# Routing in batches of four tiles inside the attention loop, one row copy per tile, shared rope factors, shared expert in the expert loop

### Which function is being tuned?

```
x = x + ga * linear_attention(layernorm(x) * (1 + ca) + sa)
h = layernorm(x) * (1 + cb) + sb
xn = rmsnorm(h, gamma1)
q, k, v = xn @ q_w + q_b, xn @ k_w + k_b, xn @ v_w + v_b    # 16 heads of 64
q, k = rope(q), rope(k)
attn = softmax(where(causal, q k' / 8, -inf))
attn_out = (attn v) @ o_w + o_b + xn
an = rmsnorm(attn_out, gamma2)
shared = gelu(an @ sh_w1 + sh_b1) @ sh_w2 + sh_b2
aff = softmax(an @ router_w + router_b)                     # 31 experts
gates = aff where among the 3 largest, else 0
routed = sum over e of gates[e] * (gelu(an @ re_w1[e] + re_b1[e]) @ re_w2[e] + re_b2[e])
out = x + gb * (shared + routed + an + attn_out)
```

### Which lines change?

- Routing works on batches of four tiles. For batches 0 to 5 each of its steps is put at the end of one unit of the attention loop (the unit's number modulo 8 selects the step); what is left of batch 5 and batches 6 and 7 follow the loop. Its small buffers lie in parts of the score tiles that the causal mask leaves unused.
- A normalised row is stored once per tile (`t_rows`). Before each choice's four writes GpSimd copies that choice's gate and slot into the rows' last two columns; it waits for the writes of the choice before.
- The rope factors are kept once for q and k; the -0.125 for q goes into q's weights and bias.
- GpSimd adds `an` to `attn_out`, which takes the place of two matmuls per tile in the shared expert; the shared expert's steps are spread over the expert loop.
- The tables of slots are made by float instead of bit operations.

The diff, cut to its core:

```diff
+        t_rows = sb("t_rows", [P, 2, TB, ROW])
+        t_ms = sb("t_ms", [P, TB])
+        spot = sb("spot", [P, NE + TOPK * TB + 2 + TOPK])
+        red = sb("red", [P, TB])
+        idx8 = sb("idx8", [P, TB, 8], U32)
+        gate_id = sb("gate_id", [P, 2, TOPK, TB, 2])
+        dest = sb("dest", [P, 2, TB * TOPK], U32)
...
+        logit = under(0, 2, 0, TB * NR).rearrange("p (t e) -> p t e", e=NR)
+        aff = under(0, 2, P, TB * NR).rearrange("p (t e) -> p t e", e=NR)
+        onehot = under(0, 3, 0, TB * TOPK * NR).rearrange("p (t k e) -> p t k e", k=TOPK, e=NR)
+        placed = under(1, 3, 0, TB * TOPK * NR).rearrange("p (t k e) -> p t k e", k=TOPK, e=NR)
+        place = under(1, 2, 0, TB * NE).rearrange("p (t e) -> p t e", e=NE)
+        chosen = under(1, 2, P, P // 2).bitcast(BF16).rearrange("p (t e) -> p t e", e=NE)
+        before_bf = under(1, 2, P + P // 2, P // 2).bitcast(BF16)
+        ones_bf = under(0, 1, 0, P // 2).bitcast(BF16)
...
-        rope = sb("rope", [P, 4, SEQ], where=wab)
+        rope = sb("rope", [P, 2, SEQ], where=wab)
...
-        rows3 = sb("rows3", [P, 2, TT * TOPK, ROW])
-        dest = sb("dest", [P, GROUPS, TT * TOPK], U32)
...
+        T_SQUARE, T_AN, T_TURN, T_LOGIT, T_EXP, T_SOFT, T_PICK, T_CHOOSE, T_RANK, T_SEND = (13, 14, 15, 16, 17, 18, 19, 20, 21, 22)
+
+        def batch_at(u, first):
+
+            b, r = divmod(u - first, PAIR)
+            return b if r == 0 and 0 <= b < NB and u < UNITS else None
...
+            def send(b, k):
+
+                if b == 0 and k == 0:
+                    pool.wait_ge(x_clear, 80)
+                pool.wait_ge(dest_ready, b + 1)
+                if k:
+                    pool.wait_ge(sent[b % 2], SENT * (b // 2) + 16 * TB * k)
+                nc.gpsimd.tensor_copy(t_rows[:, b % 2, :, D:ROW], gate_id[:, b % 2, k]).then_inc(cols_set, 1)
+                pool.wait_ge(cols_set, b * TOPK + (k + 1))
+                for t in range(TB):
+                    at = t * TOPK + k
+                    nc.gpsimd.indirect_dma_start(x_rows, bass.IndirectOffsetOnAxis(dest[:, b % 2, at:at + 1], 0),
+                                                 t_rows[:, b % 2, t, :], None).then_inc(sent[b % 2], 16)
+
+            def add_an(b):
+                pool.wait_ge(an_ready, b + 1)
+                ab = ao_all[:, b * TB:(b + 1) * TB, :]
+                nc.gpsimd.tensor_tensor(ab, ab, t_rows[:, b % 2, :, 0:D], ALU.add).then_inc(ao_plus, 1)
...
+                for k in range(TOPK):
+                    if batch_at(u - 1, T_SEND + k) is not None:
+                        send(batch_at(u - 1, T_SEND + k), k)
+                if batch_at(u - 1, T_TURN) is not None:
+                    add_an(batch_at(u - 1, T_TURN))
...
-            def send(g):
-                pool.wait_ge(x_clear, 80)
-                pool.wait_ge(copied3, g + 1)
-                pool.wait_ge(dest_ready, g + 1)
-                for n in range(TT * TOPK):
-                    nc.gpsimd.indirect_dma_start(x_rows, bass.IndirectOffsetOnAxis(dest[:, g, n:n + 1], 0),
-                                                 rows3[:, g % 2, n, :], None).then_inc(sent[g % 2], 16)
-
             phase_end(pool, t_done_all)
-            for g in range(GROUPS):
-                send(g)
+            for b in range(NB):
+                for k in range(TOPK):
+                    if b * PAIR + T_SEND + k + 1 >= UNITS:
+                        send(b, k)
+                if b * PAIR + T_TURN + 1 >= UNITS:
+                    add_an(b)
...
+            nc.scalar.activation(w_src[:, :, 0, :], w_src[:, :, 0, :], ACT.Copy, scale=-0.125).then_inc(w_split, 1)
...
+            def t_squares(b):
+                act.wait_ge(o_added, (b + 1) * PAIR)
+                if b:
+                    act.wait_ge(an_ready, b)
+                if b >= 2:
+                    act.wait_ge(sent[b % 2], SENT * (b // 2))
+                    act.wait_ge(anT_done, b - 1)
+                    act.wait_ge(ao_plus, b - 1)
+                for t in range(TB):
+                    m = nc.scalar.activation(t_rows[:, b % 2, t, 0:D], ao_all[:, b * TB + t, :], ACT.Square, accum_out=t_ms[:, t:t + 1])
+                m.then_inc(t_msd, 1)
+                act.wait_ge(t_msd, b + 1)
+                nc.scalar.activation(t_ms[:], t_ms[:], ACT.Sqrt, bias=eps_col, scale=1.0 / D).then_inc(t_rms, 1)
+
+            def save_an(b):
+                act.wait_ge(x_lo, b + 1)
+                act.wait_ge(anT_done, b + 1)
+                nc.scalar.activation(an_t[:, b, :], bank[int(b == NB - 1)][:], ACT.Copy).then_inc(anT_ready, 1)
+
+            def gate_exp(b):
+                act.wait_ge(lg_ready, b + 1)
+                nc.scalar.activation(logit, logit, ACT.Exp).then_inc(ex_ready, 1)
...
+                if batch_at(u, T_SQUARE) is not None:
+                    t_squares(batch_at(u, T_SQUARE))
+                if batch_at(u, T_TURN) is not None:
+                    save_an(batch_at(u, T_TURN))
+                if batch_at(u, T_EXP) is not None:
+                    gate_exp(batch_at(u, T_EXP))
...
-            def copy_rows(g):
-
-                if g >= 2:
-                    act.wait_ge(sent[g % 2], 16 * TT * TOPK * (g // 2))
-                nc.scalar.activation(rows3[:, g % 2].rearrange("p (t k) d -> p t k d", k=TOPK)[:, :, :, 0:D],
-                                     an[:, g % 2].unsqueeze(2).to_broadcast([P, TT, TOPK, D]), ACT.Copy).then_inc(copied3, 1)
...
+            t_squares(NB - 1)
+            gate_exp(NB - 2)
+            save_an(NB - 1)
+            gate_exp(NB - 1)
...
+            def shared_hidden(b):
+                act.wait_ge(gT_done, b + 1)
+                if b:
+                    act.wait_ge(sh_down, b)
+                nc.scalar.activation(gates_t[:], bank[7][0:NE, :], ACT.Copy).then_inc(gT_ready, 1)
                 act.wait_ge(sh_up, b + 1)
-                if b >= 2:
-                    act.wait_ge(sh_down, b - 1)
-                nc.scalar.activation(sh_hid[:, b % 2], bank[6 + b % 2][:], ACT.Gelu,
-                                     bias=cols[:, K_B1 + NR:K_B1 + NE]).then_inc(sh_act, 1)
+                nc.scalar.activation(sh_hid, bank[6][:], ACT.Gelu, bias=cols[:, K_B1 + NR:K_B1 + NE]).then_inc(sh_act, 1)
...
+            def turn_an(b, to):
+
+                pe.wait_ge(an_ready, b + 1)
+                if b:
+                    pe.wait_ge(rank_read, b * 2 if b < NB - 1 else b * 2 - 2)
+                for t in range(TB):
+                    m = nc.tensor.transpose(to[:, t * P:(t + 1) * P], t_rows[:, b % 2, t, 0:D], ident)
+                m.then_inc(anT_done, 1)
+
+            def logits(b, to):
+
+                pe.wait_ge(anT_ready, b + 1)
+                for t in range(TB):
+                    m = mm(to[:, t * NE:t * NE + NR], an_t[:, b, t * P:(t + 1) * P], wr[:])
+                m.then_inc(lg_done, 1)
+
+            def ranks(b, to):
+
+                pe.wait_ge(t_set, 1)
+                pe.wait_ge(chosen_ready, b + 1)
+                flat = chosen.rearrange("p t e -> p (t e)")
+                for s in range(TB):
+                    mm(to[:, s * NE:TB * NE], before_bf if s == 0 else ones_bf, flat[:, 0:(TB - s) * NE],
+                       start=s == 0, stop=False, skip_group_check=True)
+                for s in range(TB):
+                    m = mm(to[:, TB * NE:(TB + 1) * NE], ones_bf, flat[:, s * NE:(s + 1) * NE],
+                           start=False, stop=s == TB - 1, skip_group_check=True)
+                m.then_inc(rank_done, 1)
+
+            def routing(u):
+
+                for first, work_on in ((T_TURN, turn_an), (T_LOGIT, logits), (T_RANK, ranks)):
+                    b = batch_at(u, first)
+                    if b is not None:
+                        pe.wait_ge(q_saved, min(u + 3, UNITS))
+                        work_on(b, bank[0])
...
                 turn(u, 0)
+                routing(u)
                 if u + TB < UNITS:
                     project_v(u + TB)
...
+            b6 = NB - 2
+            logits(b6, bank[2])
+            turn_an(b6 + 1, bank[1])
+            ranks(b6, bank[3])
+            logits(b6 + 1, bank[4])
+            ranks(b6 + 1, bank[5])
...
             def shared_up(b):
-                if b >= 2:
-                    pe.wait_ge(sh_act, b - 1)
-                mm(bank[6 + b % 2][:], sh_w[:, 0, :], an_t[:, b, :]).then_inc(sh_up, 1)
-
-            def shared_down(b):
-
-                if b >= 2:
-                    pe.wait_ge(sh_link, b - 1)
+                if b:
+                    pe.wait_ge(sh_link, b * 2)
+                for t in range(TB):
+                    m = nc.tensor.transpose(bank[7][0:NE, t * P:(t + 1) * P], gates[b][:, t, :], ident)
+                m.then_inc(gT_done, 1)
+                if b:
+                    pe.wait_ge(sh_act, b)
+                mm(bank[6][:], sh_w[:, 0, :], an_t[:, b, :]).then_inc(sh_up, 1)
+
+            def shared_down(b, half):
+                pe.wait_ge(gT_ready, b + 1)
```

(214 more changed lines are left out.)

215 lines of the change are left out of this document (29 added, 186 removed).

### Where does the old version spend its time?

One profiled execution on the slowest core, in us unless ns is written; L12 is line 12 of the kernel. 1 busy time (PEld: TensorE's weight loads), 2 busy tenths in 40 slices (PEclk: granted clock), 3 DMA queues, 4 the chain that ended last, 5 costly groups with the idle time before them and its releaser, 6 DMA issues.

```text
span 1608.3 us, 31511 instructions
## 1 busy us (share of the span) xinstructions
PE 1232.3 (77%) x10500; PEld 859.2 (53%) x10500; DVE 1065.8 (66%) x2878; ACT 855.0 (53%) x2083; POOL 848.6 (53%) x694
## 2 busy tenths in 40 slices
PE   4776999999703999999999999999997334965650
PEld 2343666666502556666666666666665332765540
DVE  7764777777585877777778787777774543233325
ACT  3443444444322777778777777777774532022210
POOL 0227777888222645445454445454451377567774
PEclk7776999999856999999999999999999556988875
DMA  9999930000101222222222222322221011377746
GB/s 335 409 409 408 290 41 2 2 2 2 41 0 26 64 70 72 69 77 72 72 76 67 78 75 66 80 71 70 78 68 34 22 54 52 97 215 217 211 132 218
DMA packets 144552, 178.66 MB, mean 111 GB/s; under 512 B 23664, under 2 KB 106640, under 8 KB 144272
## 3 DMA queue, kind: packets, MB, share of 16 engines
q1 hardware_dynamic: 128016, 153.50, 31.1%
q0 software_dynamic: 7168, 14.79, 2.6%
q10 hardware_dynamic: 9216, 8.43, 1.8%
HBM read 59.37 MB, written 87.91 MB: 92 GB/s over the span
## 4 chain that ended last, share of the span: by engine, by line
SPq 21%; PE 21%; issue 14%; DVE 14%; DMA 14%; POOL 10%; ACT 5%; DVEq 0%; ACTq 0%; POOLq 0%
SPq L402 16%; PE bank L826 11%; DMA slab_k<-slab_k 8%; POOL y_rows L566 7%; PE pt_banks L826 5%; SPq L414 5%; DMA inv_rows<-rinv_t 5%; POOL x_rows L554 2%; PE bank L895 1%; PE bank L952 1%; DVE rinv_t L1502 1%; DVE sq_qkn L1393 1%; ACT spare L643 1%; DVE work L1381 1%; DVE kf L1381 1%
## 5 line engine op out<-in xcount | busy, mean ns | idle before, releaser
L530 POOL TENSOR_TENSOR slab_k<-slab_q 128x512 f32<-128x512 f32 x128 | 167.0, 1306 | 336.5 <-DVE slab_q L1474 336.5
L711 ACT ACTIVATE slab_v<-pt_banks 128x256 f32<-128x256 f32 (+3 forms) x256 | 180.6, 705 | 133.6 <-PE pt_banks L1060 133.6
L706 ACT ACTIVATE slab_q<-slab_q,low 128x128 f32<-128x128 f32 (+2 forms) x384 | 219.3, 573 | 8.3 <-DVE low L1488 8.3
L1474 DVE TENSOR_TENSOR slab_q<-slab_k,rope 128x1024 f32<-128x1024 f32 x128 | 173.6, 1359 | 68.3 <-DMA slab_k<-slab_k 68.2
L1488 DVE CUSTOM_DVE_ANT_0 slab_q<-bank,const 128x128 f32<-128x128 f32 (+2 forms) x384 | 180.0, 504 | 19.5 <-PE bank L826 18.9
L826 PE MATMUL bank<-k_hl,q_hl 64*128 64x256 f32 (+2 forms) x1152 | 151.4, 367 | 26.4 <-DVE low L1488 21.6
L1060 PE MATMUL pt_banks<-const,slab_q 128*128 128x128 f32 x1024 | 154.0, 283 | 15.4 <-ACT slab_v L711 15.4
L826 PE MATMUL bank<-slab_v,mod_store 128*64 128x512 f32 (+3 forms) x1024 | 152.0, 439 | 1.7 <-issue 1.7
L566 POOL DMA_INDIRECT y_rows<-slab_v,slab_q x128 | 123.0, 961 | 57.2 <-issue 38.1
L494 POOL TENSOR_SCALAR work<-work,small 128x512 f32<-128x512 f32 x64 | 127.8, 1997 | 45.2 <-ACT work L630 41.8
L1060 PEld LDWEIGHTS pt_banks<-const,slab_q 128*128 128x128 f32 x1024 | 108.7, 141 | 74.5 <-ACT slab_v L711 42.6
(11 more groups left out here) (284 smaller groups left out, 2660.5 us busy)
## 6 DMA issues: line engine op xcount, KB each, us to landing
x_rows<-slab_x SPq DMA_DIRECT2D x5, 13000.0 KB, 80.5
slab_k<-slab_k SPq DMA_DIRECT2D x512, 64.0 KB, 2.0
mod_store<-inv_rows SPq DMA_DIRECT2D x128, 128.0 KB
slab_q<-x_rows SPq DMA_DIRECT2D x128, 65.0 KB
w_in<-w_rows ACTq DMA_DIRECT2D x64, 128.5 KB
w_in<-w_rows SPq DMA_DIRECT2D x64, 128.5 KB
w_rows<-in_w SPq DMA_DIRECT2D x2, 2048.0 KB, 54.1
picks<-y_rows SPq DMA_DIRECT2D x4, 768.0 KB, 4.7
```

Of the source, the lines that this page charges most:

```text
L530: nc.gpsimd.tensor_tensor((q_rot, k_rot)[which][:, u % 2, :], part[:, 2 * which, :], part[:, 2 * which + 1, :], ALU.add).then_inc((q_ready ...
L706: nc.scalar.activation(pr, pr, ACT.Exp, bias=low[:, t, h:h + 1], scale=-1.0, accum_out=rsum[:, u % 2, t, h:h + 1]).then_inc(p_exp, 1)
L711: nc.scalar.activation(pt[:, :, 0:t + 1, t * P:(t + 1) * P], pt_banks[:, :, 0:(t + 1) * P].rearrange("p h (k q) -> p h k q", q=P), ACT.Cop ...
L1474: v.tensor_tensor(part[:, k, :], raw[:, k, :], rope[:, k, :], ALU.mult).then_inc((q_part, k_part)[which], 1)
```

### How fast was the old version?

| what | value |
|---|---|
| time, median of 3 runs | 1613.66 us (1610.90 to 1617.74) |
| profiled execution, its own time | 1610.14 us |
| its span | 1608.3 us |
| PE busy | 1232.3 us (77%) |
| DVE busy | 1065.8 us (66%) |
| ACT busy | 855.0 us (53%) |
| POOL busy | 848.6 us (53%) |

### What was predicted before the run?

The prediction took GpSimd's row writes to bound the stretch behind the attention loop. From 1613.7 us it took off 94 us gained there and added 57 us paid in the loop: 1577 us, range 1545 to 1618.

### Did it help?

The kernel now needs 3.6% less time.

| what | before | after |
|---|---|---|
| median | 1613.81 us (1610.90 to 1617.74, 4 runs) | 1558.82 us (1557.33 to 1560.98, 4 runs) |
| span of the profiled execution | 1608.3 us | 1559.2 us |
| first to last scaling of the context in the attention loop | 541.6 to 1237.6: 696.0 us | 545.3 to 1264.9: 719.7 us |
| from there to the first write of y | 175.4 us | 97.2 us |
| first write of y to the end | 195.3 us | 197.1 us |

After stands to before as 0.9641 (95% interval 0.9611 to 0.9671): 3.6% faster. By stretch, the 49.1 us between the two spans are -78.2 behind the loop, +23.7 in the loop, +1.8 in the expert loop and what follows, and +3.6 ahead of the loop. The last is within scatter: that first scaling came at 541.6 and 549.2 us in two executions whose code up to there is the same. Each stretch is read from one execution of each kernel.

The account below looks back on a forecast made before the run.

Parts of the forecast that it names:

- GpSimd bounds the stretch behind the loop: Behind the attention loop, 158 us of routing and shared expert are set by GpSimd's 96 row writes, 1.28 us each.
- The shared expert in the expert loop is nearly free: Shared expert's steps moved into the expert loop cost almost nothing, as GpSimd's writes of y are taken to set that loop.
- The first eight writes left behind the loop hide the routing of batch 6; 94 us are won: Behind the attention loop, 32 writes remain, the first eight covering batch 6's routing; 158 us become about 64, gain 94.
- The loop pays 57 us: Attention loop lengthens by 5 us for vector, 3 for ScalarE and 1.5 for GpSimd per batch, over six batches.
- one wait of 1.05 us per unit: In the attention loop, VectorE waits only 1.05 us for the swap before the rotation.
- The way to the other side: Writes and vector work stretch each other and the swap's transfers: loop pays 130 us, time 1650 us; slower given 0.12.
- a rotation of 1.82 us beside GpSimd's sum against one of 1.46 us: Two rotation times in the attention loop, 1.82 us beside GpSimd's sum and 1.46 another time, cited for possible mutual stretching.

### Why was the prediction right, and where two of its terms were not?

The forecast was 1577 us (1545 to 1618), faster; 1558.8 us was measured. The main cause of the gain is that 64 of 96 indirect row writes, which GpSimd issues one every 1.27 us, run inside the attention loop, where GpSimd was busy only 328 of 696 us; behind the loop 32 are left. With the writes alone put back behind the loop, the kernel took 1647.9 us, 2.0% (1.7 to 2.2) longer than the kernel before, and the stretch from the loop to the first write of y grew from 97.2 to 185.3 us. With the shared expert's new place alone in the kernel before, the time stayed (ratio 1.0002, 0.9966 to 1.0038).

- "GpSimd bounds the stretch behind the loop": right. In both kernels the expert loop's first write of y follows the last row write, by 19.5 us before and 20.2 after. The shared expert, 48 us of TensorE, lay beneath the writes in the kernel before: the chain of waits runs through its matmuls there, and yet, with its steps moved to the expert loop and the writes left, TensorE waits 48.09 us for the loaded rows instead, and nothing is gained.
- "The shared expert in the expert loop is nearly free": right. From the first write of y to the end it took 195.3 us before and 197.1 after. Its place matters only now that the writes are shorter: ahead of the expert loop it cost about 12 us with two sets of buffers (1576.4 against 1564.2), and about 48 with one set (1612.6), where most batches took 11.05 us at a granted clock of 0.53.
- "The first eight writes left behind the loop hide the routing of batch 6; 94 us are won": the step that failed. 78.2 us were won. The squares of batch 7 use batch 5's row buffer for their unused output, so ScalarE waits until those rows have landed, and in its queue batch 6's exponential stands behind them. GpSimd idled 15.1 us (1287.7 to 1302.8). With batch 6 put ahead of the squares that idle time was gone and the kernel took 1546.0 us, 12.8 less (about 15 by the ratios to the kernel before).
- "The loop pays 57 us": mis-sized, 23.7 us measured (24 to 28 in four other executions). The forecast put 48 us on vector and scalar work and 9 on the writes. With the writes taken out of the loop it still took 711.7 us, so the writes cost 8 to 13, about as forecast, and the rest of routing about 16 in place of 48. The forecast let every added microsecond beyond one wait of 1.05 us per unit lengthen the loop. But VectorE was idle 158.6 us in the loop (696.0 - 537.4), 2.5 us per unit in several waits, and the 67.6 us of added work went partly into them: its idle time fell to 114.6 us, the wait for the swapped halves from 68.3 to 25.1.
- What the 16 us are is not shown. The forecast priced VectorE, ScalarE and GpSimd and put nothing on TensorE, which was busy 653 of 696 us before and got routing's 124 matmuls; with the writes out of the loop its busy time was 16.7 us above that of the kernel before and its idle time about the same, so the 16 us may as well be TensorE's. And the chain of waits of the loop before lies to 77% in SyncE's queue and its transfers. No run takes routing's matmuls out alone.
- The two misses have opposite signs: 16 us too much gain, 33 too much cost. That the total came within 18 us is partly luck.
- The way to the other side, that the writes and the vector work stretch each other to 1650 us, did not come: the loop paid 23.7 us and not 130. Some stretching exists, though the writes are not its cause: see the last section. The forecast set a rotation of 1.82 us beside GpSimd's sum against one of 1.46 us, but both had a sum beside them: the sums end 0.73 us after the start of the first (999.97 + 1.28 against 1000.52) and 0.39 us after that of the second (1010.71 + 1.29 against 1011.61). The 66 rotations of that kernel with none beside them took 1.21 us on the mean.

ScalarE's table loads were priced at 1.28 us from the kernel before, and they are that here: the load at 1290.52 starts as the reads of the squares end (1289.23 + 1.28 = 1290.51), and as it ends the next activation starts at 1291.82. The Trainium skill, ScalarE: Activation LUTs, section What ACT_TABLE_LOAD costs, gives the same 1283 ns and adds a drain of about 1380 ns per switch; the trace agrees with the first and shows no room for the second.

### What carries over to other kernels?

A stage that one engine's issue rate bounds is shortened by moving that engine's work to where the engine idles; the work of other engines that lies beneath it gains nothing from being moved first, and must be moved with it to let the new end show. To price work put into a loop, look at every engine that the work touches and at the chain that sets the loop's turn; the one wait next to the place was a poor measure here (57 us forecast, 23.7 measured, with 158.6 us of idle VectorE to go into). After such a move, look at what an in-order queue puts ahead of the first remaining piece: a scratch output in a shared buffer held back a whole batch here.

### What was not expected of the hardware?

VectorE's cast of q's rotated half grew from 643 to 1078 ns on the mean, 28 us over the loop. Two of these casts with GpSimd's sums beside them, from the timeline of the kernel after:

```profile
963.56 1.27 POOL L545 TENSOR_TENSOR slab_k<-slab_q 128x512 f32<-128x512 f32 x1 [1.23 <-DVE slab_q L1520]
...
964.49 0.63 DVE L1525 CAST q_hl<-slab_k 128x512 fp32r<-128x512 f32 x1
965.04 0.41 DVE L1525 CAST k_hl<-slab_k 128x512 fp32r<-128x512 f32 x1
...
975.30 1.49 DVE L1525 CAST q_hl<-slab_k 128x512 fp32r<-128x512 f32 x1
...
973.85 2.65 POOL L545 TENSOR_TENSOR slab_k<-slab_q 128x512 f32<-128x512 f32 x2
```

Both casts end 0.3 us after GpSimd's sum: 965.12 after 963.56 + 1.27 = 964.83, and 976.79 after 973.85 + 2.65 = 976.50. The first meets the last 0.34 us of a sum and takes 0.63 us, the second starts 1.2 us ahead of a sum's end and takes 1.49. So do the rest: all 64 casts of q in the kernel before, and 63 of the 64 after, end 0.28 to 0.30 us after a sum that ran beside them, as if each waited for it to end. k's cast, of the same shape, starts when the sums are over and takes 0.41 to 0.42 us every time. The cast of q was held up in the kernel before too, only by less.

The writes are not needed for it: with all of them behind the loop the cast still took 1058 ns on the mean. What changed there as well is that the wait for the swapped halves has shrunk, so that the sum of k can follow the sum of q without a gap (the two instructions of the row at 973.85) and meets the cast; no run changes that alone.

The Trainium skill, Trainium Architecture — The Big Picture, section What this means for kernel authors, says that of the engines' ports to SBUF only the pair that VectorE and GpSimd share contends, and as an exclusive lock. These rows agree, and give a price: up to 1.08 us more for one cast (1.49 against 0.41).
